# Value sums of the last two cross attentions with the queries on the output's partitions

## The diff under test

For the two stages after the second self attention, a head's transposed probabilities (77 x 128) become the weights and its values with the column of ones (77 x 9) move. The sums have the queries on partitions, all 16 heads side by side in one output bank: bank 0 for the first of the two stages, bank 1 for the other. VectorE divides straight from that bank ("divide"). The two copies to OG and the four transposes of each stage are gone. The order strings lose those entries, a few letters of them change places in earlier stages, and the banks of the pieces are assigned anew.

```diff
+def by_query(s):
+
+    return s > SELF2
...
-    return [("pv", u, g, kt)] + ([("save", u, g // groups)] if last else [])
+    return [("pv", u, g, kt)] + ([("save", u, g // groups)] if last and not by_query(s) else [])
...
-    out = [("oT", u, t) for t in range(TQ[s])] + [("onT", u), ("proj", u)]
+    out = ([("divide", u)] if by_query(s) else [("oT", u, t) for t in range(TQ[s])]) + [("onT", u), ("proj", u)]
...
         def output(u, n):
 
+            if by_query(u[0]):
+                return outputs[u[0] - CROSS2]
             return outputs[n if saves(u[0]) == OUTPUTS else TURNS.index(u) % OUTPUTS]
...
+                if name == "divide":
+                    u = x[1]
+                    dve.wait_ge(summed.sem, summed[("pv", u, G - 1, 0)])
+                    v = heads(output(u, 0)[:, 0:H * VW])
+                    link(dve.reciprocal(rsum[:, u[1], 0, :], v[:, :, D]))
+                    dve.tensor_tensor(On[:, u[1], 0, :].rearrange("p (h d) -> p h d", d=D), v[:, :, 0:D],
+                                      rsum[:, u[1], 0, :].unsqueeze(2).broadcast_to([P, H, D]), ALU.mult)\
+                       .then_inc(divided.sem, 1)
...
                 if name == "onT":
                     s, b = x[1]
-                    pe.wait_ge(emptied_by_vector.sem, emptied_by_vector[("oT", x[1], TQ[s] - 1)])
+                    if by_query(s):
+                        pe.wait_ge(divided.sem, divided[("divide", x[1])])
+                    else:
+                        pe.wait_ge(emptied_by_vector.sem, emptied_by_vector[("oT", x[1], TQ[s] - 1)])
...
+                if by_query(s):
+                    for h_item, i in [(item, i) for item in items for i in range(HI[s])]:
+                        h = head_of(h_item, i)
+                        if x[2] == 0 and i == 0:
+                            pe.wait_ge(saved.sem, saved[("save", (SELF2, u[1]), s - CROSS2)])
+                        ins = pe.matmul(output(u, 0)[:, h * VW:(h + 1) * VW], turned(h_item)[0:LC, i * n:(i + 1) * n],
+                                        ctx_V[:, CTX_OF[s], h * VW:(h + 1) * VW], start=True, stop=True)
+                    ins.then_inc(summed.sem, 1)
+                    return
```

More of the change, by code:

```diff
@@ L294, in table_of @@
     return ACT.Exp if x[0] == "tk" or (x[0] == "ex" and x[1][0] == SELF0) else None
-NO_BANK = ("ln", "lnx", "cn", "cnx", "stack", "m", "tkend", "keep", "kb", "out", "ex", "pv", "save")
+NO_BANK = ("ln", "lnx", "cn", "cnx", "stack", "m", "tkend", "keep", "kb", "out", "ex", "pv", "save", "divide")
 EX_ON_V = [[0, 0, 0, 0], [2, 11, 10, 14], [10, 14, 10, 10], [0, 8, 0, 0], [7100], [7], [1]]
@@ L348, in engines_of @@
         return "VP"
-    if name in ("lnx", "cnx", "stack", "m", "tkend"):
+    if name in ("lnx", "cnx", "stack", "m", "tkend", "divide"):
         return "V"
@@ L395 @@
     ("qeerrrggggrqggeerrreeggqeerrqrrgeggrrrqmmeeeqeeeqoofqmmeemmmqooeoggmmmggfmmmmfmmggmmmfmmmhhmfgmo"
-     "fohaofaoofaooohhhooooooahhoafooiiiihhhoomfcmmcfmffnncmppffnnnmnnhhcnffcnnnppkkfhhppppkkanhnnhann"
+     "fohaofaoofaooohhhooooooahhoafooiiiihhhoomfcmmcfmffnncmppffnnnmnnhhcnfcfnnnppkkfhhppppkkanhnnhann"
      "nnnahnnnppopnnooaopppoopppcpppcppbcppbabdcacdbdbajjjjcaannaiidcnndiinmmmmnllllmmcbppcappabpapkkd"
-     "bkadodakiiboodcodboodciicmdbcddcmllcbdkkkpmbbplmlmmbpopjkppndjjjdodannandnndaobllloboobccalcbbjj"
+     "bkadodakiiboodcodboodciicmdbcddcmllcbdkkkpmbbplmlmmboppjkppndjjjdodannandnndaobllloboobccalcbbjj"
      "jpcajccppanpppnndancdnndabaaabacbdcacdcbdbbdaabadcdddbbbbdadcbbiiiiimimmmiiiiimmmmmiiimiimmmmmmm"
-     "mmmaaaaaiiiimmmmmmmmaaaaaaaaaaaiiiimmmmmmmmaaa"),
+     "mmmaaaaaiiiimmmmmmmmaaaaaaaaaaiiiimmmmmmmmaa"),
     ("eeqggggqgegeegegeegeqqqgqgqeeeeeqfeeeeqqggggffggfghhffahffaahhhfhhhiiiihhfcmfffccffhhfffkkhhkahh"
      "hakaooccbcbbdaaddjjccajnjnaiiiinmmllllbpappaakkdbbkddkioociddcicbcdbilildkklplkjpkdjbjjddannnkaa"
-     "blbbclccljjljljjacdaanccaddbcaaabbaaadccbdcdcbdbabddddbbbbadcbiiiiiimmiiiiimmmiiimiimmmaaaaaaiii"
+     "blbcblccljjljljjacdaanccaddbcaaabbaaadccbdcdcbdbabddddbbbbadcbiiiiiimmiiiiimmmiiimiimmmaaaaaaiii"
      "immmaaaaaaaaaaiiiimaa"),
     ("rrrrrrrrrrrergrrmmqoommmmoeommmmmmmmmmgmooaoooooooaoafoohiioiicmmmnnppnnncnmcnnppfkkppknnannnhnn"
-     "nkpponopapoppppcppbpacdbcbajjajjdcidiiinmmnlllmlpcacbpkkdaoakkbodidobimdcdimcicbllpmkbbmlklpkjpo"
-     "nmkdjjjdandoooboclalbbljcjacljppppjpnnndnabcddbbdcbdaabiiiimmiiiiiiimiiimmiimmmmaiiiimmmaaaaaiii"
-     "immmmma"),
+     "nkpponopapoppppcppbpacdbcbajjajjdicdiiinmmnlllmlpcacbpkkdaoakkbodidobimdcdimcicbllpmkbbmlklkpjpo"
+     "nmkdjjjdandoooboclalbbljcjacljppppjpnnndnabcddbbdcbdaabiiiimmiiiiiiimiiimmiimmmmaiiiimaaaaaiiiim"
+     "mma"),
     ("qqqqqqaaccabaacqcbdaadccbdabddicdbaiccbiikdkkbdkabalcldjlbjljjcacdbdbdbaaaaa"),
@@ L411 @@
 BANK_DIGITS = [
[L412 to L416, removed]
+    "012345012345123045124305140253142051240351203145203154203152031423014250431250341520345120435123",
+    "045120354102351403251043251040342054210432510342510324513402513402540123542053402534250341250342",
+    "510342510345213054230514243023450215305413402513402350431540213502453204150154310534124134213024",
+    "502413415343150425041502304310543051432052052015041530340421542431520431502431540125431531025314",
+    "512451425142035124035120514230514302154320432105432105432105432105432105432105",
 ]
 FILL_DIGITS = [
[L419 to L423, removed]
+    "000000000000000000000000000000000000000000000100000000000000000000000000000000000000000000000000",
+    "000000000000000000010001000000001000000000000000000001000000000000000000000000000000000000000000",
+    "00000000010130004060000000000000000000000000000000000000000000000000000000000010006040000a000100",
+    "20000000000000100030000010000010000000100570000i600000000000000000000012000000201000040000000020",
+    "1000700100000a0000000000000000000000000000000086l65000f02086l60000m66000f02085",
 ]
@@ L655, in pixart_four_layers @@
         saved = Count(sem("outputs_saved"), named(ACT_ORDER, "save"))
+        divided = Count(sem("output_divided"), named(DVE_ORDER, "divide"))
         def wait_normed(engine, x):
@@ L709, in before_in_output @@
                 return last_save(TURNS[turn_ - OUTPUTS]) if turn_ >= OUTPUTS else None
-            if u[0] > SELF2:
-                return ("save", (u[0] - 1, u[1]), n)
             return last_save([v for i, v in enumerate(TURNS) if v[0] < SELF2 and i % OUTPUTS == n][-1])
```

## The computation

```python
def _attn(q, k, v, mask):
    scale = 1.0 / np.sqrt(HD)
    s = jnp.einsum('bqhd,bkhd->bhqk', q, k) * scale
    s = jnp.where(mask, s, jnp.finfo(s.dtype).min)
    a = jax.nn.softmax(s, axis=-1)
    return jnp.einsum('bhqk,bkhd->bqhd', a, v)
...
qc = (xc @ cq_W).reshape(b, s, H, HD)
kc = (cond_tokens @ ck_W).reshape(b, LC, H, HD)
vc = (cond_tokens @ cv_W).reshape(b, LC, H, HD)
cross = _attn(qc, kc, vc, cond_kv_mask[:, None, None, :]).reshape(b, s, d) @ co_W
x = x + g_x * cross
```

## Where the time went without the edit

| what | value |
|---|---|
| device time, median of 3 | 283.43 us (279.8, 283.6, 283.43) |
| the profiled execution | its span is 281.6 us on its slowest core, 276.0 us on its fastest; a device time of its own is not recorded |
| PE busy | 253.3 us, 90% |
| DVE busy | 215.2 us, 76% |
| ACT busy | 190.4 us, 68% |
| granted TensorE clock of the slowest core | 0.956 |
| chain that ended last | PE 55%, DVE 25%, ACT 9%, issue 5% |

### One profiled run, no edit

One profiled execution on the slowest core, in us unless ns is written; L12 is line 12 of the kernel. 1 busy time (PEld: TensorE's weight loads), 2 busy tenths in 40 slices (PEclk: granted clock), 3 DMA queues, 4 the chain that ended last, 5 costly groups with the idle time before them and its releaser, 6 DMA issues.

```text
span 281.6 us, 8366 instructions; the slowest of 8 cores (276.0 to 281.6 us)
## 1 busy us (share of the span) xinstructions
PE 253.3 (90%) x3036; PEld 176.8 (63%) x3049; DVE 215.2 (76%) x871; ACT 190.4 (68%) x533; POOL 90.3 (32%) x144
## 2 busy tenths in 40 slices
PE   5969999999989999999989999677999999878875
PEld 2535666556657778877767786356789757634532
DVE  5379999999863457589999968999999999345361
ACT  4525477789999979889699745568562587505542
POOL 4300046120308472033883516837651000000110
PEclk9779999999999999999999759968999999999999
DMA  6889500000000000000000000000000000000000
GB/s 141 244 260 335 218 2 4 3 2 4 2 3 9 0 2 2 3 2 3 0 0 5 5 0 3 0 2 2 0 3 0 2 0 2 3 0 3 1 0 12
DMA packets 3073, 9.07 MB, mean 32 GB/s; under 512 B 779, under 2 KB 2008, under 8 KB 2648
## 3 DMA queue, kind: packets, MB, share of 16 engines
q1 hardware_dynamic: 2528, 8.34, 9.8%
q10 hardware_dynamic: 504, 0.18, 0.2%
HBM read 8.41 MB, written 0.07 MB: 30 GB/s over the span
## 4 chain that ended last, share of the span: by engine, by line
PE 55%; DVE 25%; ACT 9%; issue 5%; DMA 3%; POOL 2%; SPq 0%; DVEq 0%; ACTq 0%; POOLq 0%
PE bank L1405 15%; PE outputs L1717 6%; PE bank L1458 4%; DVE left L1345 4%; PE bank L1527 3%; PE bank L1658 3%; DVE top L1339 2%; DVE left L1132 2%; DVE top L1351 2%; ACT PQ L1048 2%; PE outputs L1733 2%; DMA ada_then_heads<-in_ada 2%; PE bank L1601 2%; PE bank L1621 2%; PE bank L1568 2%
## 5 line engine op out<-in xcount | busy, mean ns | idle before, releaser
L842 POOL TENSOR_TENSOR rstd<-veps,half_neg 128x1 f32<-128x1 f32 x27 | 15.2, 561 | 117.4 <-DVE veps L1118 117.4
L1315 DVE TENSOR_REDUCE mmax<-bank 128x1 f32<-128x512 f32 x64 | 40.4, 683 | 4.2 <-PE bank L1527 3.9
L943 ACT ACTIVATE PT<-bank 128x512 f32<-128x512 f32 x64 | 35.0, 602 | 5.0 <-PE bank L1658 4.3
L1048 ACT ACTIVATE PQ_others<-bank,shift 128x77 f32<-128x77 f32 (+1 forms) x144 | 33.2, 344 | 7.4 <-DVE shift L1348 5.8
L1048 ACT ACTIVATE PQ<-bank,shift 128x77 f32<-128x77 f32 (+2 forms) x80 | 25.5, 437 | 13.3 <-DVE shift L1324 11.0
L1324 DVE TENSOR_REDUCE shift<-bank 128x4 f32<-128x308 f32 (+2 forms) x56 | 26.7, 516 | 7.3 <-PE bank L1568 4.0
L945 ACT ACTIVATE PT<-bank 77x512 f32<-77x512 f32 (+2 forms) x40 | 22.5, 603 | 4.7 <-PE bank L1405 3.9
L1206 DVE COPY PT<-bank 77x512 f32<-77x512 f32 (+2 forms) x32 | 21.2, 681 | 5.3 <-PE bank L1405 5.3
L1405 PE MATMUL bank<-ident,PQ_others 128*77 128x128 f32 (+1 forms) x144 | 22.8, 297 | 1.6 <-ACT PQ_others L1048 1.4
L1421 PE MATMUL bank<-spread_out 128*128 128x512 bf16 (+3 forms) x89 | 22.1, 319 | 0.8 <-issue 0.3
L858 POOL TENSOR_SCALAR left<-left 128x308 f32<-128x308 f32 x16 | 15.7, 982 | 19.7 <-DVE left L1132 18.7
(11 more groups left out here) (169 smaller groups left out, 581.0 us busy)
## 6 DMA issues: line engine op xcount, KB each, us to landing
W<-in_w SPq DMA_DIRECT2D x1, 1920.0 KB, 25.9
ada_then_heads<-in_ada SPq DMA_DIRECT2D x1, 1664.0 KB, 10.4
Wg<-in_raw SPq DMA_DIRECT2D x1, 1088.0 KB, 20.1
rows<-in_row SPq DMA_DIRECT2D x1, 896.0 KB, 17.2
context_then_hidden<-in_wc SPq DMA_DIRECT2D x1, 512.0 KB, 14.2
rope<-in_rope SPq DMA_DIRECT2D x1, 512.0 KB, 20.3
vrows<-in_vrow SPq DMA_DIRECT2D x1, 448.0 KB, 12.9
W<-in_w SPq DMA_DIRECT2D x1, 384.0 KB, 20.4
```

Source lines behind the costliest of these rows:

```text
L943: act.activation(to, frm, ACT.Exp, scale=SCALE).then_inc(ready_by_scalar.sem, 1)
L1048: ins = act.activation(unturned(b, n)[:, k], src[:, k], ACT.Exp, bias=shift[:, b, n % slots, i:i + 1], scale=1.0 if s == TOPK16 else -1.0)
L1315: dve.tensor_reduce(mmax[:, b, t, h:h + 1], src[:, :], AX, ALU.max).then_inc(empty, 1)
```

## Expected

The last two cross attentions are one chain with PE busy for most of it; 0.6 to 2.1 us added against 0.90 removed a stage gave a middle of 0.9 us more for both, forecast 284.0 us, between 280.3 and 286.8.

## Measured

Run time went up by 1.6%.

| what | before | after |
|---|---|---|
| device time, median of 5 each | 282.19 us (279.8 to 283.6) | 287.16 us (285.72 to 287.33) |
| ratio, with its 95% interval | | 1.0164 [1.0111, 1.0216] |
| the profiled execution | span 281.6 us on its slowest core | 285.72 us, span 283.9 us on its slowest core |
| mean granted clock of the eight cores in the trace | 0.956 to 0.980 | 0.950 to 0.970 |

The kernel became slower, by 1.1 to 2.2%. The page of after: its span, the busy times (us, share of the span, instructions), the granted clock in 40 slices and the chain by engine.

The account below looks back on a forecast made before the run.

Parts of the forecast that it names:

- the order and the banks of earlier stages change slightly, which I count as nothing: Stages ahead of the last two cross attentions: their slightly changed order and banks were put at no time.
- the sum: Last two cross attentions: 0.6 to 2.1 us of PE work added against 0.90 us removed, a stage.
- the load of 128 columns sets the pace: Value sums of the last two stages: loading 128-column weights, not moving 9 columns, sets a pass at 0.06 to 0.11 us.
- the middle: Both last stages together: 0.9 us more, between 0.6 us less and 2.4 us more.
- the row that it cites: Timeline of the kernel before: two loads of 128 columns took 0.30 us; the pass estimate came from it.
- Its upper end, 1.2 us more a stage: Each of the last two stages: the slow end of a range starting at 0.3 us less.
- the copy of the output and its transposes: End of each of the two stages: second-half copy, 0.38 us, and two transposes, 0.45 us, leave the path; 0.90 us end to end.
- reciprocal and product: Division at the end of each of the two stages: both stay, now on the outputs' bank.
- way to a slowdown of over 2%: Non-overlapping loads, 0.19 us or more each, plus worse order in earlier stages: about 290 us; slower had chance 0.05.

## Review

### Why the prediction missed the time

The forecast was 284.0 us, between 280.3 and 286.8, no change by the 2% bound. Measured were 287.16 us against 282.19, ratio 1.0164 [1.0111, 1.0216], slower. The main cause lies in the last two cross attentions: by the traces they took 34.5 us before and 38.3 after, medians of the cores. About 2.0 us of the 3.8 is the pace of the 128-column weight loads, 0.109 us for each of 32 passes a stage, net of the copying that was saved; the other 1.8 is TensorE's clock, which fell to 1.2 GHz there on every core. The second cause is the changed order and bank assignment of the earlier stages, 0.8 to 1.5 us on the least disturbed core. With the new value sums alone, everything else in its old order, the kernel took 1.0072 [1.0042, 1.0102] of the time of before. What divides the loss between the two is known only roughly: from that ratio to 1.0164 is 0.9%, on different chips, and the two intervals allow anything from 0.1 to 1.7%.

- The step "the order and the banks of earlier stages change slightly, which I count as nothing" failed. Five pairs of neighbouring pieces change places, and 296 of the 462 pieces with a bank get another one. With the old order the part ahead of the last two stages took 198.0 us on the least disturbed core, as in the kernel before on the same chip (198.7 on another); in the traces with the new order it took 199.5 to 201.1 there. With the new order and the old sums the kernel took 1.0117 [1.0000, 1.0234] of before, of which 0.3% is from a bank that I chose badly. One swap accounts for 0.6 us on every core, by the rows of the traces, as it wasn't run alone: VectorE's division in the top-16 cross attention now stands ahead of other ready work and waits 0.65 us for TensorE's transposes, and that stretch takes 5.1 us on all 40 cores traced with the new order and 4.5 on all 24 with the old. Which of the other swaps or banks costs the rest wasn't tried.
- The clock was not in the sum at all, a term put at nothing that measured about 1.8 us in the two stages. In the change the granted clock fell from 2.4 to 1.2 GHz on all eight cores in both stages, within or up to 1.7 us behind the 24 narrow passes. On the slowest core, in the first of the two stages, PE was busy for 2.00 of 2.00 us where it fell, and two keep-warm matmuls then took 0.87 us. With 9 columns moving, the last stage took 10.6 to 12.4 us by core; with 128 moving the clock stayed at 2.4 GHz and the stage took 10.7 us on every core, and the time of the kernel went from 286.06 to 283.67 us on the same chip, with intervals of the two ratios that overlap. The Trainium skill, page "TensorE: Matmul & The Clock Gate", section "Why this matters for your kernels", says that drops of the clock are avoided by leaving no idle gaps between bursts of matmuls. This trace doesn't agree as far as PE's busy time goes: it shows no gap in the 2.00 us in which the clock fell.
- It said that the load of 128 columns sets the pace and put a pass between 0.06 and 0.11 us, then took the middle. A pass took 0.109 us: the mechanism was right and the middle was mis-sized. The upper end comes out of the row that it cites (two loads in 0.30 us, of which one alone takes 0.19); nothing in that row gives the lower one. Its upper end, 1.2 us more a stage, is near what load alone costs: with 128 columns moving instead of 9, which kept the clock at 2.4 GHz, the stages took 1.0 us more than before, each, 2.0 in all where the sum's middle had 0.9. (That middle on top of 283.43 us, the median it started from, gives 284.3 and not 284.0, which changes nothing.) With half the passes, in bf16, they took 1.4 and 1.5 us less than before and the kernel 0.9968 [0.9925, 1.0011] of it, in spite of the new order.
- It named what is removed, the copy of the output and its transposes, 0.90 us a stage, rightly: they are gone from the chain, and reciprocal and product took the same 0.27 and 0.30 us from the new bank.

The prediction's way to a slowdown of over 2% paired a worse order with loads of 0.19 us that don't overlap. The order did get worse; the loads overlapped, at 0.109 us.

### What to carry to other kernels

Swapping which operand is the weights is priced by the columns loaded: a head's load of 9 columns became one of 128, and 0.9 us of saved copying cost about 1.9 us of loads in each stage, so count passes times the load before counting what is saved. Full busy time doesn't say that the clock holds: under 24 moves of 9 columns behind 128-column fp32 loads it fell to 1.2 GHz. So read the granted clock of the stretch, and where loads set the pace anyway, try moving more columns, which here cost 0.1 us for 24 passes and kept the clock up. When a change brings a new order for work that it doesn't touch, time the order by itself; here the traces put 0.6 us to one swapped pair, and the order as a whole 0.8 to 1.5 us ahead of the stages that the change was about.

### What the runs showed of the hardware

- An fp32 pass with 77 x 128 weights took 0.109 us at 2.4 GHz with 9 columns moving and 0.112 with 128 (2.62 and 2.69 us for 24), and 0.142 to 0.164 us on average over 24 passes where the clock fell among the first of them (3.42 and 3.94 us).
- The same weights read as bf16, at every second element, took about 0.025 us a pass (0.10 us for 4), a quarter of the fp32 pass and not half.
- In the change the granted clock fell to 1.2 GHz within or up to 1.7 us behind 24 fp32 passes of 9 columns, in both stages of every core. With 128 columns moving, and with bf16 passes of 9 columns, it fell on no core between the value sums and the end of either stage.
